# Gated cross-attention block: the mask added by TensorE, minimum and exponentials read from PSUM

**Profiler page.** How to read it: one execution, slowest core, us unless ns; L and a number is a source line. 1 busy time by engine, 2 the same in 40 slices (tenths; PEclk the granted TensorE clock), 3 DMA queues, 4 the chain that set the end, 5 groups by cost and what they waited for, 6 DMA issues and landing times.

```text
span 349.5 us, 6845 instructions
## 1 busy us (share of the span) xinstructions
PE 313.4 (90%) x2171; PEld 288.1 (82%) x2171; DVE 277.9 (80%) x855; ACT 235.4 (67%) x595; POOL 129.7 (37%) x151
## 2 busy tenths in 40 slices
PE   8398787669799979999899979997999799999996
PEld 8386777458699968998799969996999699988976
DVE  0778799987978897889798897889788998857443
ACT  0255963297766986589557976697659974896392
POOL 7232499233412550436033531345134604350300
PEclk9899989998899998999899989999899999999999
DMA  6943000200001100110011000110011000100101
GB/s 132 265 135 121 3 0 0 63 0 0 3 0 62 62 2 0 62 53 11 0 60 45 15 0 5 55 60 0 0 63 60 3 0 3 60 2 0 47 16 62
DMA packets 12982, 13.35 MB, mean 38 GB/s; under 512 B 1780, under 2 KB 12396, under 8 KB 12956
## 3 DMA queue, kind: packets, MB, share of 16 engines
q1 hardware_dynamic: 11004, 11.52, 10.5%
q10 hardware_dynamic: 1824, 1.30, 1.6%
q0 software_dynamic: 128, 0.21, 0.7%
HBM read 8.83 MB, written 4.19 MB: 37 GB/s over the span
## 4 chain that ended last, share of the span: by engine, by line
PE 40%; DVE 20%; issue 18%; POOL 12%; ACT 7%; DMA 2%; SPq 0%; POOLq 0%; DVEq 0%; ACTq 0%
PE ps_h L919 13%; PE ps_m L919 10%; PE ps_m L1096 6%; DVE xn L647 5%; POOL prob L405 4%; POOL r L367 3%; PE ps_t L927 3%; ACT prob L527 3%; POOL q_cos L376 3%; PE ps_s L919 2%; DVE pT_lo L652 2%; DMA w_raw<-in_ctx_tail 2%; DVE w_tern L745 1%; PE ps_t L1049 1%; DVE vw_lo L728 1%
## 5 line engine op out<-in xcount | busy, mean ns | idle before, releaser
L376 POOL TENSOR_TENSOR q_cos<-q_cos,q_sin 128x256 f32<-128x256 f32 x32 | 25.9, 809 | 131.6 <-DVE q_sin L704 131.6
L919 PE MATMUL ps_h<-x1nT_hi,w_tern 128*128 128x512 f32 x128 | 58.1, 454 | 0.9 <-ACT hT_hi L556 0.9
L1096 PE MATMUL ps_m<-w_tern,hT_hi 128*128 128x256 f32 x224 | 56.8, 292 | 0.1
L919 PE MATMUL ps_h<-x1nT_lo,w_tern 128*128 128x512 f32 x128 | 55.0, 430 | 0.0
L1096 PE MATMUL ps_m<-w_tern,hT_lo 128*128 128x256 f32 x224 | 54.6, 282 | 0.0
L527 ACT ACTIVATE prob<-s_neg,s_min 128x154 f32<-128x154 f32 x128 | 52.3, 412 | 0.5 <-DVE s_min L765 0.4
L556 ACT ACTIVATE h_all<-ps_h,b_sb 128x512 f32<-128x512 f32 x64 | 44.1, 689 | 12.4 <-PE ps_h L919 10.6
L919 PE MATMUL ps_m<-vw_hi,pT_hi 128*128 128x256 f32 (+1 forms) x160 | 46.8, 292 | 0.4 <-DVE pT_lo L652 0.3
L818 DVE TENSOR_TENSOR hT_lo<-h_all,hT_hi 128x512 fp32r<-128x512 f32 x64 | 41.7, 681 | 6.5 <-ACT hT_hi L556 6.5
L405 POOL TENSOR_TENSOR prob<-prob,p_inv 128x512 f32<-128x512 f32 x32 | 33.4, 1043 | 32.3 <-DVE p_inv L769 32.3
L919 PE MATMUL ps_m<-vw_lo,pT_hi 128*128 128x256 f32 (+1 forms) x160 | 45.0, 281 | 0.0
(11 more groups left out here) (132 smaller groups left out, 831.9 us busy)
## 6 DMA issues: line engine op xcount, KB each, us to landing
x_sb<-in_x SPq DMA_DIRECT2D x8, 512.0 KB, 3.6
out_x<-x_both SPq DMA_DIRECT2D x8, 384.0 KB, 2.5
h_all<-in_w1t SPq DMA_DIRECT2D x1, 1024.0 KB, 15.3
w_raw<-in_w2t SPq DMA_DIRECT2D x1, 1024.0 KB, 5.4
out_x<-x_both SPq DMA_DIRECT2D x8, 128.0 KB, 1.7
w_raw<-in_ctx_main SPq DMA_DIRECT2D x1, 512.0 KB
wo_raw<-in_wo ACTq DMA_DIRECT2D x2, 256.0 KB, 11.4
x_both<-in_wq ACTq DMA_DIRECT2D x1, 256.0 KB, 10.8
```

What stands on the lines that cost most here:

```text
L376: pool.tensor_tensor(q[:], q[:], q_sin[t % 2][:], ALU.add).then_inc(q_roped, 1)
L919: m = pe.matmul(dst, lhs, rhs, start=(n == 0), stop=(n == len(pairs) - 1))
L1096: m = pe.matmul(dst, a[:, c, P * t:P * (t + 1)], w[:, c, :], start=(c == 0 and a is hT_hi), stop=(c == NF - 1 and a is hT_lo))
```

**Timings so far.**

| | before |
|---|---|
| median of 3 runs | 352.24 us |
| profiled execution | 351.29 us |
| its span | 349.5 us |
| PE busy | 313.4 us (90%) |
| DVE busy | 277.9 us (80%) |
| ACT busy | 235.4 us (67%) |
| POOL busy | 129.7 us (37%) |
| granted TensorE clock, mean | 0.961 |

**Computes.**

```python
# x (4, 1024, 256), ctx (4, 154, 256), mask (4, 154), 4 query heads on one key/value head of 64
def xattn(x, mem, mask, rms_scale, q_w, kv_w, out_w):
    xn, mn = rmsnorm(x, rms_scale), rmsnorm(mem, rms_scale)
    q = einsum('BTD,NDH->BTNH', xn, q_w)
    k, v = einsum('BSD,cKDH->cBSKH', mn, kv_w)
    q, k = rope(q) * 64 ** -0.5, rope(k)
    logits = einsum('BTKGH,BSKH->BKGTS', q, k)
    masked = where(mask, logits, -2.3819763e+38)
    probs = softmax(masked, axis=-1)
    enc = einsum('BKGTS,BSKH->BTKGH', probs, v)
    return einsum('BTNH,NHD->BTD', enc, out_w)

def ffn(x, W1, b1, W2, b2):           # 256 -> 1024 -> 256, ternary weights
    h = gelu(x @ ternary(W1).T + b1)
    return h @ ternary(W2).T + b2

x = x + tanh(g_xattn) * xattn(layernorm(x), ctx, mask, ...)
x = x + tanh(g_ffn) * ffn(layernorm(x), ...)
```

**Change tried.** The mask bias becomes a fourth product of each score bank: a 128 x 128 tile filled with 1/128, times the mask row that lies on all 128 partitions, broadcast over the two heads of the bank. VectorE no longer writes `s_neg`: one reduction reads both banks and gives the minima of the four heads. ScalarE's exponentials read `ps_s` directly. The scores of the next tile now wait for `exp_done` of the tile before instead of `s_masked`. In ScalarE's order the exponentials of tile 0 come ahead of the hi part of query tile 2 and of the first `x1n` part, and those of tile 1 ahead of the second `x1n` part and the hi part of query tile 3.

```diff
@@ -79,8 +79,9 @@
         b1_sb = sb("b1_sb", [P, NF])
         b2_gated = sb("b2_gated", [P, D])
         mask_u8 = sb("mask_u8", [P, B, S], U8)
-        mask_bias = sb("mask_bias", [P, B, S])
-        mask_now = sb("mask_now", [P, S])
+        mask_bias = sb("mask_bias", [P, B, S], F32R)
+        mask_lhs = sb("mask_lhs", [P, P], F32R)
+        k_prod = [sb(f"k_prod{j}", [P, CT * C]) for j in range(2)]
 
         ctx_bn = sb("ctx_bn", [P, CT, 6])
         ctx_mv = sb("ctx_mv", [P, CT, 2])
@@ -170,7 +169,9 @@
         def psum(name):
             return [ctx.enter_context(nc.psum_tensor(f"{name}{j}", [P, 512], F32)) for j in range(2)]
 
-        ps_t, ps_m, ps_s, ps_h = psum("ps_t"), psum("ps_m"), psum("ps_s"), psum("ps_h")
+        ps_t, ps_m, ps_h = psum("ps_t"), psum("ps_m"), psum("ps_h")
+        ps_both = ctx.enter_context(nc.psum_tensor("ps_s", [P, 2, 512], F32))
+        ps_s = [ps_both[:, j, :] for j in range(2)]
 
 
 
@@ -343,6 +344,7 @@
             pool.memset(ctx_sb[:, B, :], 0.0).then_inc(ctx_zeroed, 1)
             pool.memset(neghalf[:], -0.5).then_inc(const_set, 1)
             pool.memset(ones_sb[:], 1.0).then_inc(const_set, 1)
+            pool.memset(mask_lhs[:].bitcast(F32), 1.0 / P).then_inc(const_set, 1)
             pool.dma_start(gate_raw[:, :], gates.partition_broadcast(P)).then_inc(gate_in, 16)
             pool.dma_start(mask_u8[:], mask.partition_broadcast(P)).then_inc(mask_in, 16)
             pool.dma_start(b2_raw, b2.partition_broadcast(P)).then_inc(b2_in, 16)
@@ -522,9 +524,9 @@
 
                 def exps(t):
 
-                    act.wait_ge(s_masked, i * NT + (t + 1))
+                    act.wait_ge(s_least, i * NT + (t + 1))
                     for h in range(H):
-                        e = nc.scalar.activation(prob[t][:, h, :], s_neg[t % 2][:, h, :], ACT.Exp,
+                        e = nc.scalar.activation(prob[t][:, h, :], ps_s[h // 2][:, S * (h % 2):S * (h % 2 + 1)], ACT.Exp,
                                                  bias=s_min[t % 2][:, h:h + 1], scale=-1.0,
                                                  accum_out=p_sum[:, t, h:h + 1])
                     e.then_inc(exp_done, 1)
@@ -583,13 +585,13 @@
                 if isinstance(i, int) and i == 0:
                     sum_weights(1)
                 norm2()
+                exps(0)
                 q_hi(2)
                 x1n_hi(0)
-                exps(0)
+                setup_part(("y", 2))
+                exps(1)
                 x1n_hi(1)
-                setup_part(("y", 2))
                 q_hi(3)
-                exps(1)
                 setup_part(("y", 3))
                 exps(2)
                 p_hi(0)
@@ -752,17 +752,11 @@
                     lo_part(t_use(i, f"q{t}"), qT_lo[t % 2][:].rearrange("p a b -> p (a b)"),
                             t_bank(i, f"q{t}")[:, 0:D], qT_hi[t % 2][:].rearrange("p a b -> p (a b)"))
 
-                def mask_and_min(t):
-
+                def least(t):
                     dve.wait_ge(s_filled, i * NT + (t + 1))
-                    s, least = s_neg[t % 2], s_min[t % 2]
-                    dve.tensor_tensor(s[:, 0, :], ps_s[0][:, 0:S], mask_now[:], ALU.add).then_inc(s_first, 1)
-                    for h in range(1, H):
-                        dve.tensor_tensor_reduce(
-                            s[:, h, :], ps_s[h // 2][:, S * (h % 2):S * (h % 2 + 1)], mask_now[:],
-                            1.0, 3.4e38, ALU.add, ALU.min, least[:, h:h + 1])
-                    dve.wait_ge(s_first, i * NT + (t + 1))
-                    dve.tensor_reduce(least[:, 0:1], s[:, 0, :], AX.X, ALU.min).then_inc(s_masked, 1)
+                    dve.tensor_reduce(s_min[t % 2][:].rearrange("p (a j) -> p a j", a=HP),
+                                      ps_both[:, :, 0:2 * S].rearrange("p a (j s) -> p a j s", j=2),
+                                      AX.X, ALU.min).then_inc(s_least, 1)
 
                 def inverse(t):
                     dve.wait_ge(exp_done, i * NT + (t + 1))
@@ -857,28 +851,24 @@
                 q_lo(0)
                 rope(i, p, 1)
                 statistics2()
-                if p == 0:
-                    dve.tensor_copy(mask_now[:], mask_bias[:, b, :]).then_inc(mask_now_set, 1)
                 ffn_out(0)
-                if p == 0:
-                    dve.wait_ge(mask_now_set, b + 1)
-                mask_and_min(0)
+                least(0)
                 q_lo(1)
                 shift2()
                 rope(i, p, 2)
                 ffn_out(1)
-                mask_and_min(1)
+                least(1)
                 q_lo(2)
                 rope(i, p, 3)
                 x1n_lo(0)
                 ffn_out(2)
                 inverse(0)
                 x1n_lo(1)
-                mask_and_min(2)
+                least(2)
                 q_lo(3)
                 inverse(1)
                 ffn_out(3)
-                mask_and_min(3)
+                least(3)
                 p_lo(0)
                 inverse(2)
                 if nxt:
@@ -1031,11 +1021,14 @@
                     pe.wait_ge(t_lo, t_use(i, f"q{t}") + 1)
                     if isinstance(i, int) and i == 0 and t == 0:
                         pe.wait_ge(kk_set, 4)
+                        pe.wait_ge(mask_set, 1)
                     else:
-                        pe.wait_ge(s_masked, i * NT + t)
+                        pe.wait_ge(exp_done, i * NT + t)
+                    mask2 = mask_bias[:, b, :].rearrange("p (j s) -> p j s", j=1).to_broadcast([P, 2, S])
                     for a in range(HP):
                         m = products(ps_s[a][:, 0:2 * S],
-                                     [(qT_hi[t % 2][:, a, :], kk_hi[:, b, :]), (qT_hi[t % 2][:, a, :], kk_lo[:, b, :]),
+                                     [(mask_lhs[:], mask2),
+                                      (qT_hi[t % 2][:, a, :], kk_hi[:, b, :]), (qT_hi[t % 2][:, a, :], kk_lo[:, b, :]),
                                       (qT_lo[t % 2][:, a, :], kk_hi[:, b, :])])
                     m.then_inc(s_filled, 1)
 
```

More of the change, by code:

```diff
@@ L107, in flamingo_block @@
         qT_lo = [sb(f"qT_lo{j}", [P, HP, P], F32R) for j in range(2)]
-        s_neg = [sb(f"s_neg{j}", [P, H, S]) for j in range(2)]
         s_min = [sb(f"s_min{j}", [P, H]) for j in range(2)]
@@ L152, in flamingo_block @@
         b2_raw = of_x1.take(D)
-        k_a, k_b = (s_neg[j][:].rearrange("p h s -> p (h s)")[:, 0:CT * C].rearrange("p (t j c) -> p t j c", t=CT, j=2)
-                    for j in range(2))
+        k_a, k_b = (k_prod[j][:].rearrange("p (t j c) -> p t j c", t=CT, j=2) for j in range(2))
         wq_s = prob[0][:].rearrange("p h s -> p (h s)")[:, 0:KD * H * C].rearrange("p (k n) -> p k n", k=KD)
@@ L193, in flamingo_block @@
             sem(n) for n in ("v_filled", "v_hi_set", "v_set", "v_tail_set", "vw_filled", "vw_hi_set", "vw_set"))
-        w_summed, w_total, w_scaled, w_thr_set, w_low_set, w_set, b2_set, mask_f_set, mask_now_set = (
+        w_summed, w_total, w_scaled, w_thr_set, w_low_set, w_set, b2_set, mask_set = (
             sem(n) for n in ("w_summed", "w_total", "w_scaled", "w_thr_set", "w_low_set", "w_set", "b2_set",
-                             "mask_f_set", "mask_now_set"))
+                             "mask_set"))
         t_filled, t_hi, t_lo = sem("t_filled"), sem("t_hi"), sem("t_lo")
         m_filled, m_read = sem("m_filled"), sem("m_read")
-        s_filled, s_first, s_masked = sem("s_filled"), sem("s_first"), sem("s_masked")
+        s_filled, s_least = sem("s_filled"), sem("s_least")
         h_filled, h_gelu, h_split = sem("h_filled"), sem("h_gelu"), sem("h_split")
@@ L717, in _ @@
             dve.wait_ge(mask_in, 16)
-            dve.tensor_scalar(mask_bias[:], mask_u8[:], MASK_FILL, -MASK_FILL, ALU.mult, ALU.add).then_inc(mask_f_set, 1)
+            dve.tensor_scalar(mask_bias[:], mask_u8[:], MASK_FILL, -MASK_FILL, ALU.mult, ALU.add).then_inc(mask_set, 1)
             dve.wait_ge(gate_set, 1)
@@ L721, in _ @@
             dve.tensor_scalar(b2_gated[:], b2_raw, gate[:, 1:2], None, ALU.mult).then_inc(b2_set, 1)
-            dve.wait_ge(mask_f_set, 1)
             def vw_lo_part(n):
@@ L933, in keep_warm @@
                     pe.matmul(ps_h[1][:, 0:P], ones_sb[:], ones_sb[:], start=True, stop=True)
-            pe.wait_ge(const_set, 2)
+            pe.wait_ge(const_set, 3)
             keep_warm(30)
```

**Forecast.** TensorE, without a gap in a step's first half, was taken as the bound. Six full steps at 3.3 us make 20 us, the first two perhaps 1 us together, giving 373 us, range 361 to 384 us.

**After the run.** Slower: a run takes 15.0% more time than it did.

The kernel after takes 404.75 us (median of 10 runs, 399.1 to 410.34), the one before 352.25 us in the same comparison. The ratio is 1.150, with a 95% interval of 1.136 to 1.163. The runs of either kernel spread over 10 to 11 us (before: 346.11 to 356.55 us), and the time after goes with the clock: the execution of 399.1 us had a mean granted TensorE clock of 0.940, that of 410.34 us one of 0.907. The profiled execution took 405.55 us, its span is 403.7 us.

A forecast was written before the change was run, and what follows sets the result against it.

The forecast's parts named there:

- about 2.5 us before tile 1's scores: Middle steps: TensorE stands still that long until tile 0's exponentials, put right behind the normalisation, have ended.
- a little more at later tiles: Tiles 2 and 3: ScalarE waits for scores that wait for its own last exponentials; no separate size given.
- VectorE's relief: Less VectorE work might bring the normalisation forward, so tile 0's exponentials end near 150.1 instead of 150.6 us.
- a short dip of the clock: TensorE's clock falling briefly behind the idle stretches; allowed for within the range, with no size of its own.
- 3.3 us each and 20 us in all: Added time of the six full steps, from following the chain to each step's last exponential, 3 to 4 us more.
- Perhaps 1 us together: Added time of the first two steps, which have no second feed-forward product.
- The mask matmuls: Two more TensorE matmuls a tile, 0.29 us, so 1.15 us a step.
- VectorE's and ScalarE's gain: VectorE's one read of 616 columns takes some 0.8 us, saving about 0.5 us a tile; exponentials stay near 0.41 us.

**Why the prediction was wrong.**

The prediction said slower, by the wait of the scores for the exponentials; direction and mechanism were right. Its time of 373 us and the upper end of its range, 384 us, were too low: the kernel took 404.75 us.

**The main cause.** The score banks exist once. Since the exponentials read them, each tile's scores wait for the exponentials of the tile before, and ScalarE in its turn waits for what TensorE makes behind those scores. The kernel before with just that wait and the order of ScalarE that it compels took 402.2 us against 352.6 us; with that order and without the wait it took 355.6 us, so the wait alone is worth 46.6 us. With a second pair of banks for every other tile from the third step on, the changed kernel took 371.3 us instead of 404.75 us.

**The middle steps: mechanism right, wait near the measured one.** The prediction read from the timeline that TensorE would stand still for about 2.5 us before tile 1's scores and a little more at later tiles. Measured were 2.8 us, none at tile 2, and 0.50 to 0.65 us at tile 3. That the 2.5 us fit is partly luck: the prediction's own rows gave 3.0 us, and 2.5 us only with help from VectorE that didn't come. It had hoped that VectorE's relief might bring the normalisation ahead of the exponentials forward by 0.5 us; it didn't. In the middle step looked at, GpSimd's part of it was there at 171.03 us and VectorE had finished the minimum at 171.31 us. But in VectorE's order the "lo" part of query tile 1 stands ahead of the normalisation's factor, and it waited 0.55 us for ScalarE's "hi" part, which waited for TensorE's transposes. Those stand behind the scores of tile 0, which had become two mask matmuls longer. From the small exponential that opens the step to the start of the normalisation it was 3.14 us, before 2.94 us.

**The clock: a term left to the range.** The prediction put "a short dip of the clock" into its range and not into its sum. Behind each 2.8 us wait the granted clock fell from 1.00 to 0.50 for a while, in the step looked at from 177.1 to 180.5 us, so that query products came 0.22 us apart instead of half of that, and ScalarE's next input came later. With products that nobody reads in place of the idle time, the clock behind the waits stayed at 1.00 and the kernel took 394.0 us, 10.8 us less. The kernel before had such stretches too: of its eight steps (one for each group of rows) the last six had four, against nine after; the difference accounts for some 8 us. With 3.4 us of waits and 1.1 us of mask matmuls in each, these six steps are 4.6 to 7.8 us longer, 35.2 us in all, where the prediction had 3.3 us each and 20 us in all. That was less than the two terms that it named itself, 2.5 us of wait and 1.15 us of mask matmuls, and with no clock in it.

**The first two steps: the step that failed.** "Perhaps 1 us together", because they have no second feed-forward product. They are 10.2 and 7.8 us longer. The missing product makes it worse and not better, as the timelines read: in a middle step 16 matmuls of the second feed-forward product, 1.9 us together, stand ahead of each tile's scores and hide as much of the trip, and without them every round trip lies open, three waits of 4.25, 2.14 and 2.17 us in the first step and 8.6 us in all in the second. (No run put such work into the first two steps.) Part of these waits replaced older ones for VectorE: TensorE's idle time grew by 6.3 and 4.0 us, the rest is busy time, by mask matmuls and a clock of 0.88 and 0.86 where it was 0.95 and 0.92. That the wait is the cause shows in the kernel before with the new order, where putting in the wait alone made these steps 9.2 and 10.9 us longer. In the first step, moreover, the exponentials of tile 0 stand behind two weight sums of 1.9 us each in ScalarE's order. The prediction took an argument on tiles with work to hide a wait and carried it to steps without such work. In the profiled pair 33 us are missing from the forecast: 17 us in the first two steps, some 8 us by the clock in the six others, 7 us by waits and mask matmuls of 4.5 us a step instead of 3.3 us, and 1 us ahead of the first step.

**The mask matmuls.** Predicted 1.15 us a step; measured 0.14 us each at the full clock, 1.1 us a step. Without them the kernel took 394.9 us, 9.9 us less.

**VectorE's and ScalarE's gain.** The minimum over 616 columns takes 0.80 us, as predicted, and VectorE's busy time fell by 13.5 us. The exponentials start 0.365 us apart from PSUM, where it was 0.41 us from SBUF; the prediction had no gain there. The Trainium skill ("Perfetto Trace Analysis", section "Optimizing Scalar/DVE Operations") gives ScalarE 93 ns of access overhead on SBUF and 51 ns on PSUM; the measured 0.045 us of difference agree. Both gains are swallowed by the waits: 53.5 us of VectorE's idle time end with the scores.

**ScalarE's order.** Alone it cost little: 355.6 us against 352.6 us. The prediction had no term for it, and at 3.1 us, with an interval of 1 to 7 us, it is a small part of the loss.

**What to carry to other kernels.**

When a consumer is moved from an SBUF copy to the PSUM bank itself, the bank is held for as long as the consumer takes and for all that stands ahead of it in its engine's order; ask first which producer wants that bank next, and walk the trip tile by tile, above all in the steps that have no other work to hide it. A second pair of banks in six of the eight steps was worth 33.5 us here, more than any instruction saved. The same advice stands in the Trainium skill ("Perfetto Trace Analysis", section "Matmuls": independent groups should rotate through different banks), and this kernel shows its price. A new wait also costs what the lower clock behind it takes: each of the six waits of 2.8 us was followed by a stretch at 1.2 GHz that cost 1.5 to 1.7 us.

**What the runs showed of the hardware.**

The same waits do not always cost the same: a middle step of the kernel after is 41.9 us at a mean clock of 0.96 and 43.6 us at 0.92, with waits of the same length. In each of the six waits of 2.8 us for the exponentials the low clock followed. Not every shorter idle stretch is followed by it. Ahead of the transposes of the next group TensorE stood still for 2.06 us before and for 2.00 us after; before, the stretch from 168 to 172 us behind it had a clock of 0.57, and after, the stretch behind it had 1.00:

```profile
168.00:172.00 4.00, 4.00 (x15) 3.23 (x14) 3.97 (x7) 2.39 (x5) 0.00 (x0) 0.57 0.00 0
198.00:202.00 4.00, 3.15 (x20) 2.80 (x21) 3.97 (x9) 2.63 (x5) 0.00 (x0) 1.00 0.00 0
```

Of the five such stretches in steps 3 to 7 of the kernel after, three were followed by the low clock and two were not. What decides between the two was not tried. Adding 108 idle products to a kernel made it 10.8 us faster, which a count of work alone would never show.
